# A written-out order for query batches 0 and 1 with the rest of the keys, and token sums of the values from ScalarE's accumulator

**Profiler page.** The page is one execution under the profiler, slowest core; times in us unless marked ns, Lnnn a source line. Parts: engine busy times, 40 slices in busy tenths (PEclk is TensorE's granted clock), DMA queues, the critical chain, the costliest instruction groups (busy, mean ns, idle before and its releaser), DMA issues.

```text
span 879.6 us, 17588 instructions
## 1 busy us (share of the span) xinstructions
PE 818.5 (93%) x6217; PEld 523.9 (60%) x6217; DVE 640.8 (73%) x1361; ACT 473.6 (54%) x792; POOL 477.8 (54%) x389
## 2 busy tenths in 40 slices
PE   6899999999999979958599999999999999999797
PEld 5445464645546445735357758668577586585564
DVE  5964737465463954584798998998998989989444
ACT  4754545636454454332385583783855846837432
POOL 2551524325152323254588596786886876857723
PEclk9989999999999989868799999999999999999999
DMA  8600000000000000113132251340431413403310
GB/s 318 190 1 25 25 1 24 0 24 0 24 24 0 1 1 2 25 36 82 24 79 56 58 122 21 66 107 12 95 78 48 115 22 78 108 12 82 69 31 25
DMA packets 83149, 46.41 MB, mean 53 GB/s; under 512 B 71874, under 2 KB 76554, under 8 KB 83106
## 3 DMA queue, kind: packets, MB, share of 16 engines
q1 hardware_dynamic: 83106, 45.84, 20.6%
HBM read 24.79 MB, written 4.25 MB: 33 GB/s over the span
## 4 chain that ended last, share of the span: by engine, by line
PE 33%; issue 23%; POOL 21%; DVE 17%; ACT 3%; DMA 1%; SPq 1%; POOLq 0%; DVEq 0%; ACTq 0%
PE bank L687 7%; PE bank L671 6%; POOL kexp L483 6%; POOL w L483 4%; POOL work L546 3%; POOL xhat L483 3%; PE bank L838 2%; DVE xhat L1536 2%; PE bank L936 2%; POOL rstd L487 2%; POOL wkp_s L483 1%; PE bank L709 1%; PE bank L918 1%; PE bank L903 1%; DVE featT L1789 1%
## 5 line engine op out<-in xcount | busy, mean ns | idle before, releaser
L483 POOL TENSOR_TENSOR kexp<-scores,kexp 128x1024 f16<-128x1024 f32 x32 | 70.0, 2186 | 115.7 <-ACT kexp L1213 115.7
L483 POOL TENSOR_TENSOR wkp_s<-sq_f,wkp_s 128x512 f16<-128x512 f32 x64 | 82.6, 1291 | 82.3 <-DVE wkp_s L1732 82.3
L1560 DVE TENSOR_REDUCE kdg<-sq_f 128x8 f32<-128x512 f32 x64 | 43.8, 684 | 86.5 <-ACT sq_f L1203 86.5
L838 PE MATMUL bank<-hT,wq_s 128*128 (+1 forms) x384 | 100.6, 402 | 0.1
L671 PE MATMUL bank<-wk_s,hT 128*128 128x512 f16 x384 | 93.9, 381 | 0.0
L671 PE MATMUL bank<-wkp_s,hT 128*128 128x512 f16 x384 | 93.3, 379 | 0.0
L687 PE MATMUL bank<-kexp,xhat 128*128 128x512 f16 x384 | 89.0, 379 | 2.1 <-POOL kexp L483 1.4
L918 PE MATMUL bank<-xhat,wi_s 128*128 128x512 f16 x336 | 81.7, 379 | 1.6 <-DVE hT L2027 1.6
L546 POOL TENSOR_TENSOR work<-work,qrec 128x512 f32<-128x512 f32 x64 | 69.9, 1092 | 18.8 <-DVE qrec L1771 18.8
L483 POOL TENSOR_TENSOR w<-work,w 128x512 f16<-128x512 f32 x64 | 73.6, 1155 | 9.2 <-ACT w L1286 9.2
L936 PE MATMUL bank<-wo_s,kexp 128*128 128x256 f16 x672 | 77.6, 273 | 0.0
(11 more groups left out here) (193 smaller groups left out, 1751.3 us busy)
## 6 DMA issues: line engine op xcount, KB each, us to landing
x_in<-in_L_attn_x SPq DMA_DIRECT2D x16, 512.0 KB, 3.5
work<-k_scratch SPq DMA_DIRECT2D x7, 512.0 KB, 4.0
out_x<-xhat SPq DMA_DIRECT2D x7, 512.0 KB
scores<-w SPq DMA_TRANSPOSE x128, 2.5
row_a<-rows_scratch SPq DMA_DIRECT2D x8, 256.0 KB, 3.4
hT<-in_wk_t SPq DMA_DIRECT2D x1, 1024.0 KB, 6.9
featT<-in_L_attn_Wk SPq DMA_DIRECT2D x1, 1024.0 KB, 8.9
kexp<-in_L_attn_Wq SPq DMA_DIRECT2D x1, 1024.0 KB, 8.0
```

The costliest lines, as they stand in the source:

```text
L483: return pool.tensor_tensor(out, value, hi, ALU.subtract)
L838: op = pe.matmul(bank[PROJ_BANKS[p % 2]][:, :], wq_s[:, st, c, p * P:(p + 1) * P], hT[:, b, mv, c, :], start=(a == 0 and c == 0), stop=(a ...
L1560: dve.tensor_reduce(kdg[s % 2][:, :], heads(sq_f[s % 2][:, :]), AX.X, ALU.add).then_inc(s_kdg, 1)
```

**Old kernel.**

| | us |
|---|---|
| time, median of 3 runs (lowest, highest) | 880.65 (878.26, 880.91) |
| the profiled execution's own time | 881.44 |
| its span in the trace | 879.6 |
| TensorE busy | 818.5 (93%) |
| VectorE busy | 640.8 (73%) |
| ScalarE busy | 473.6 (54%) |
| GpSimd busy | 477.8 (54%) |

**Computes.**

```python
B, T, D, H, DH, M = 8, 512, 256, 16, 64, 64   # x: (8, 512, 256) float32
def softmax_kernel(data, P, is_query):
    dd = einsum('bhnd,md->bhnm', dn * data, P)
    diag = sum(data * data, -1) * 0.5 * dn * dn
    mx = max(dd, -1) if is_query else max(dd)      # one maximum over all the keys
    return ratio * (exp(dd - diag - mx) + EPS)
...
sa, ca, ga, sb, cb, gb = (silu(c) @ wmod) in six parts
h = layernorm(x) * (1 + ca) + sa
q, k, v = h @ Wq, h @ Wk, h @ Wv
qp, kp = softmax_kernel(q, P, True), softmax_kernel(k, P, False)
k_cumsum = kp.sum(tokens)
D_inv = 1.0 / einsum('bhnm,bhm->bhn', qp, k_cumsum)
ctx = einsum('bhnm,bhne->bhme', kp, v)
x = x + ga * (einsum('bhme,bhnm,bhn->bhne', ctx, qp, D_inv) @ Wo + bo)
h = layernorm(x) * (1 + cb) + sb
x = x + gb * sum over 2 experts of val * (relu(h @ wi.T + (h @ A.T) @ Bm.T) @ wo.T)
```

**Patch.** Two things are changed. First, the token sums that the value projection needs: before, 16 matmuls of one column with x-hat per batch made them; after, ScalarE's copy that makes `h_f` also accumulates its sum over the tokens (`accum_out`), and one VectorE instruction takes the additive part off for all batches before the query phase. Second, the calls `iteration(0, ...rest=True)` and `iteration(1, ...)` are replaced on TensorE, ScalarE, VectorE and GpSimd by lists called `opening`, which hold the same steps for batches 0 and 1 in another order, with waits of their own. In them two of the four lower halves of the last batch's key features go from GpSimd to VectorE, and the copy of the context before the last moves to `opening` on VectorE. The lists of DMA issues keep their order. The functions called in the lists are those printed above; the diff shows the head of each list.

```diff
                 if p == 0:
-                    sp.wait_ge(s_y, 2 * b) if b else sp.wait_ge(s_kl, 4 * B)
+                    if b:
+                        sp.wait_ge(s_y, 2 * b)
+                    else:
+                        sp.wait_ge(s_kl, 4 * B - 2)
+                        sp.wait_ge(s_kl2, 2)
                 sp.wait_ge(s_wh, 8 * b + p + 1)
...
-                key_lower(LAST, q)
-            iteration(0, wrap=False, late=False)
-            iteration(1, late=False)
+            def opening():
+                key_lower(LAST, 1)
+                square_lower(0, 0)
+                square_lower(0, 1)
+                key_lower(LAST, 0)
+                square_lower(0, 2)
+                weight_float(0, 0)
+                square_lower(0, 3)
+                weight_lower(0, 0)
+                weight_float(0, 1)
+                weight_lower(0, 1)
+                square_lower(0, 4)
+                weight_float(0, 2)
+                weight_float(0, 3)
+                square_lower(0, 5)
+                weight_lower(0, 2)
+                weight_lower(0, 3)
...
+            opening()
...
-                if k == 0:
+                if k == 0 and not (isinstance(u, int) and u == LAST):
                     pe.wait_ge(s_kh, 4 * u + 4)
                     pe.wait_ge(s_xl, u + 1)
-                else:
...
-                    if k == 0 and mv == LO:
+                    if k == 0 and mv == LO and not (isinstance(u, int) and u == LAST):
...
-                            pe.matmul(bank[to][:, p:p + 1], kx[:, a, j, p * P:(p + 1) * P], ones[:, :], start=(a == HI and j == 0), stop=(a == LO and j == TC - 1))
-                for c in range(DC):
-                    for a in (HI, LO):
-                        for j in range(TC):
-                            op = pe.matmul(bank[to][:, PR + c:PR + c + 1], xhat2[par][:, a, j, c * P:(c + 1) * P], ones[:, :],
-                                           start=(a == HI and j == 0), stop=(a == LO and j == TC - 1))
+                            op = pe.matmul(bank[to][:, p:p + 1], kx[:, a, j, p * P:(p + 1) * P], ones[:, :], start=(a == HI and j == 0), stop=(a == LO and j == TC - 1))
                 op.then_inc(s_sum, 1)
...
+            def last_lowers():
+                pe.wait_ge(s_kh, 4 * B)
+                pe.wait_ge(s_xl, B)
+                pe.wait_ge(s_kl, 4 * B - 2)
+                pe.wait_ge(s_kl2, 2)
+
             def value_sums():
 
                 pe.wait_ge(s_sume, B)
+                pe.wait_ge(s_vin, 1)
...
-            def g_mm(b, k):
+            def g_mm(b, k, shared=True):
                 if k == 0:
                     pe.wait_ge(s_bd, b + 1)
-                    pe.wait_ge(s_sh, 8 * b + 4)
+                    if shared:
+                        pe.wait_ge(s_sh, 8 * b + 4)
                 elif k == 3:
...
-                if rest:
-                    k_rows()
...
-                if rest:
-                    value_sums()
-                    contexts(LAST, 5)
-                    k_all_turn()
-                    shift_row()
-                if att:
...
-            iteration(0, wrap=False, late=False, rest=True)
-            iteration(1, late=False)
+            def opening():
+                query_projection(0, 0)
+                query_projection(0, 1)
+                k_rows()
+                score(0, 0)
+                query_projection(0, 2)
+                diag(0, 0)
+                query_projection(0, 3)
+                diag(0, 1)
+                score(0, 1)
+                last_lowers()
+                features(LAST, 1, 0)
+                pe.wait_ge(s_krc, 2)
+                last_lowers()
+                sums(LAST, 1, 5)
+                features(LAST, 1, 1)
+                score(0, 2)
+                diag(0, 2)
+                features(LAST, 1, 2)
+                query_projection(0, 4)
+                features(LAST, 1, 3)
+                diag(0, 3)
+                score(0, 3)
+                pe.wait_ge(s_fte, 4 * LAST + 4)
+                pe.wait_ge(s_sume, B)
+                contexts(LAST, 5)
+                pe.wait_ge(s_krc, 2)
+                value_sums()
+                query_projection(0, 5)
+                score(0, 4)
+                pe.wait_ge(s_sh, 4)
+                g_mm(0, 0, shared=False)
+                query_projection(0, 6)
+                pe.wait_ge(s_ge, 2)
+                diag(0, 4)
+                query_projection(0, 7)
+                score(0, 5)
+                diag(0, 5)
+                query_projection(1, 0)
+                diag(0, 6)
+                score(0, 6)
+                pe.wait_ge(s_cxe, B)
+                g_mm(0, 1)
+                g_mm(0, 2)
+                score(0, 7)
+                diag(0, 7)
+                query_projection(1, 1)
+                query_projection(1, 2)
+                diag(1, 0)
+                score(1, 0)
+                pe.wait_ge(s_sve, 1)
+                k_all_turn()
+                g_mm(0, 3)
...
+            opening()
...
-            def h_copy(n, c, dst, src, first=False):
+            def h_copy(n, c, dst, src, first=False, sums=True):
                 if c == 0:
                     act.wait_ge(s_modc, n + 1)
                     if not first:
                         act.wait_ge(s_hT, 2 * n)
                 act.wait_ge(s_tr, 2 * n + c + 1)
                 act.activation(dst[HI][c], src[:, :], ACT.Identity, bias=mod_cur[:, c:c + 1], scale=mod_cur[:, 2 + c:3 + c]).then_inc(s_hh, 1)
-                act.activation(h_f[:, c, :], src[:, :], ACT.Identity, bias=mod_cur[:, c:c + 1], scale=mod_cur[:, 2 + c:3 + c]).then_inc(s_hh, 1)
+                act.activation(h_f[:, c, :], src[:, :], ACT.Identity, bias=mod_cur[:, c:c + 1], scale=mod_cur[:, 2 + c:3 + c],
+                               accum_out=hsum[:, c, bass.ds(n, 1)] if sums else None).then_inc(s_hh, 1)
...
-                h_copy(B + b, c, h2, bank[H2_BANKS[c]])
+                h_copy(B + b, c, h2, bank[H2_BANKS[c]], sums=False)
...
-            def key_exps():
-                for q in range(TC):
-                    key_exp(LAST, q)
-                    if q == 0:
-                        act.wait_ge(s_gm, 1)
-                        act.activation(scale_all[:, :], mref[:, :], ACT.Exp, bias=gmax[:, :]).then_inc(s_sc, 1)
+            def scale_factors():
+                act.wait_ge(s_gm, 1)
...
-            iteration(0, wrap=False, late=False, rest=True)
-            iteration(1, late=False)
+            def opening():
+                key_exp(LAST, 0)
+                scale_factors()
+                key_exp(LAST, 1)
+                projection_hi(0, 0)
+                square(0, 0)
+                projection_hi(0, 1)
+                square(0, 1)
+                key_exp(LAST, 2)
+                key_exp(LAST, 3)
+                query_exp(0, 0)
+                k_row_copy()
+                projection_hi(0, 2)
+                square(0, 2)
+                projection_hi(0, 3)
+                square(0, 3)
+                feature_copy(LAST, 0)
+                feature_copy(LAST, 1)
+                query_exp(0, 1)
+                feature_copy(LAST, 2)
+                query_exp(0, 2)
...
+            opening()
...
-                dve.wait_ge(s_ca, u + 1)
-                dve.tensor_copy(k_raw[:, u, :], bank[to][:, 0:PR])
-                at = v_in[:, :, 0, bass.ds(u, 1)]
-                dve.tensor_tensor(at, bank[to][:, PR:PR + DC].unsqueeze(2), ca_cur[:, :].unsqueeze(2), ALU.mult).then_inc(s_sume, 1)
+                dve.tensor_copy(k_raw[:, u, :], bank[to][:, 0:PR]).then_inc(s_sume, 1)
...
+            dve.wait_ge(s_hh, 4 * B)
+            dve.scalar_tensor_tensor(out=v_in[:, :, 0, :], in0=modT[:, :, 0:2].rearrange("p b c -> p c b"), scalar=-float(T), in1=hsum[:, :, :],
+                                     op0=ALU.mult, op1=ALU.add).then_inc(s_vin, 1)
             dve.wait_ge(s_nr, B)
             dve.tensor_reduce(gmax[:, :], mref[:, :], AX.X, ALU.max, negate=True).then_inc(s_gm, 1)
-            dve.wait_ge(s_cx, LAST)
-            for q in range(2):
-                for g in range(2):
-                    op = dve.tensor_copy(ctx_raw[g * DH:(g + 1) * DH, LAST - 1, 4 * q:4 * q + 4, :],
-                                         bank[(KF_BANK, KM_BANK)[q]][g * DH:(g + 1) * DH, :].rearrange("p (a m) -> p a m", m=P)[:, :, g * M:(g + 1) * M])
-            op.then_inc(s_cxe, 1)
+
+            def context_copy():
+                dve.wait_ge(s_cx, LAST)
+                for q in range(2):
+                    for g in range(2):
+                        op = dve.tensor_copy(ctx_raw[g * DH:(g + 1) * DH, LAST - 1, 4 * q:4 * q + 4, :],
+                                             bank[(KF_BANK, KM_BANK)[q]][g * DH:(g + 1) * DH, :].rearrange("p (a m) -> p a m", m=P)[:, :, g * M:(g + 1) * M])
+                op.then_inc(s_cxe, 1)
+
+            def key_lower(q):
+
+                dve.wait_ge(s_kh, 4 * LAST + q + 1)
```

(322 more changed lines are left out.)

42 lines of the change are left out of this document (2 added, 40 removed).

**After the run.** Change in run time: -3.6%.

The kernel takes 848.96 us (median of 4 runs, 846.15 to 850.16) where it took 880.31 us (4 runs, 878.26 to 880.91): 31.4 us less, a ratio of 0.9643 with a 95% interval of 0.9612 to 0.9675. The forecast was 861 us, with 851 as its lower end: the direction was right, the size was not.

What follows compares the result with a forecast made beforehand. The prediction took TensorE as the bound up to about 320 us and no full engine from 320 to 440 us. It summed 3.2 (sums) + 13 (idle time) + 4 (clock) = 20 us, so 861 us, likely between 851 and 872.

Steps and rivals of the forecast that it cites:

- The x-hat sums hold TensorE for 0.40 us per batch, 3.2 us in all: All eight batches: removing 16 one-column matmuls per batch, on the path, was to save 8 x 0.40 = 3.2 us.
- TensorE's idle time falls from 31 to 18 us: From 320 to 440 us: the new order was to cut TensorE's idle time, a gain of 13 us.
- VectorE's work as the floor of the stretch: From 320 to 440 us: VectorE's work, about 79 us with the added lower halves, was to be the floor.
- Fewer gaps give back a quarter of what the clock costs, 4 us: From 320 to 440 us: up to 16 us lost to TensorE's clock; fewer gaps were to return 4 us.
- The stalls named in the prediction: TensorE's waits for x-hat rows (9.2 us) and first cumulative sums (6.6 us), and VectorE's for key rows (8.8 us).
- Two lower halves on VectorE add 2.7 us to its work, which raises the floor: Last key batch: two lower halves, 2.1 us each on GpSimd, were to add about 2.7 us to VectorE.
- A fixed order on four engines makes each wait for a neighbour's late item: Opening: the strongest way to the other side, growing it by 10 us to end at 888 us; chance of slower 0.04.

**Why the prediction had the direction right and the size too small.**

- **Outcome and main cause.** The kernel went from 880.3 to 849.0 us, 31.4 us less, where 20 us less (861 us, at best 851) had been forecast. The main cause is the new order of the opening (from the first query projection to iteration 2): with the token sums made as before, the order alone took 851.7 us, 28.8 us less. What it does is to give VectorE other work where the old order let it wait. VectorE is busy for 85 us in both openings, in 129.4 us before and in 96.2 us after; its idle time fell from 44.0 to 11.3 us.
- **"The x-hat sums hold TensorE for 0.40 us per batch, 3.2 us in all": right.** With them put back into the kernel after it took 851.7 instead of 849.0 us, 2.8 us more, and the key phase 0.44 us more per batch.
- **"TensorE's idle time falls from 31 to 18 us": a step that failed, by 7 us.** The mechanism was right, but its size was guessed from TensorE's side, a part of its waits being taken as gone. The idle time fell from 31.2 to 10.9 us, 20.3 us instead of 13. The prediction named VectorE's work as the floor of the stretch (79 us in 120 us), and then did not use it: the room above that floor was 41 us, far more than 13. The new list came within 11 us of VectorE's busy time.
- **"Fewer gaps give back a quarter of what the clock costs, 4 us": the other step that failed, by more than 8 us, and not a term of its own.** The quarter had no row behind it. TensorE's busy time in the opening fell by 12.9 us, 0.4 us of it the sums and the rest with the granted clock, which rose from 0.83 to 0.98. What this is worth depends on the order. With 115 extra matmuls in the old order's waits, which raised the clock to 0.96, the other matmuls were busy some 10 us less, but the kernel took 877.0 us, 3.6 us less by the medians and 5.3 us by the ratio of the runs. Most of what the faster matmuls saved there was waited away. The new order could use more of it, since TensorE is busy there for 85 of 96 us, as VectorE is: 6.9 us of extra matmuls in it cost 4.3 us.
- **The stalls named in the prediction were a small part of the cause.** It put the long waits down to the first cumulative sums (6.6 us) and the x-hat rows (9.2 us) with the key rows behind them (8.8 us on VectorE). Taking the first away alone gave 878.6 us, as TensorE then waited 6.0 and 3.6 us at the next two places. Loading the key rows earlier alone gave 877.1 us. Both, with the clock held up as well, gave 873.5 us: a quarter of what the change gained by the medians, with VectorE still idle for 38.5 of 119.7 us.
- **"Two lower halves on VectorE add 2.7 us to its work, which raises the floor": about right on the cost, wrong on the worth.** It was counted as a loss. The two took 1.2 and 2.4 us. With both back on GpSimd, which made three in a row in 6.3 us, the kernel took 853.5 us, 4.5 us more, as TensorE waited 3.9 us for the last one before the keys' features.
- **"A fixed order on four engines makes each wait for a neighbour's late item": seen, but small.** The longest wait of TensorE in the new opening is 2.4 us, for a shift that VectorE makes. The first 21.1 us of iteration 2 became 23.6 us, 2.5 us given back, as VectorE is busy for 22.6 of them.
- **Open.** How the 28.8 us of the order divide over the single moves on the four lists was not measured beyond the parts above. That VectorE's time is what counts most was tried in the new order alone, where extra work on VectorE cost 7.1 us and extra work on TensorE 4.3 us; the same load in the old order was not run, so for the old order it rests on the idle times and on the three parts together. The medians differ by 31.4 us and the two traces by 35.2 us; 1.7 us of this is a stretch at half clock between 44 and 52 us after the start: the mean granted clock of these 8 us is 0.57 before and 0.79 after, which is 6.9 and 3.4 us at 1.2 GHz. It is too early for the new order to have caused it.

**What to carry to other kernels.**

Where no engine is full and the busiest one alternates with another, take the work of the engine that ends most of the waits, here VectorE's 85 us in 129 us, as the floor, and ask what independent work the order could put into its waits. The new order ended 11 us above that floor. The waits of the engine that waits for it were the poorer guide here: removing a long wait by itself moved a part of it to the next place. And where a start-up phase reuses the steady-state loop with parts switched off, try writing out its order by hand: the loop's order is made for three stages that overlap, and here, with one or two of them missing, that was worth 28.8 us.

**What the runs showed of the hardware.**

- **Extra matmuls in the gaps hold TensorE's clock up.** The opening of the old order ran at a mean granted clock of 0.83, between the two levels of 0.5 and 1.0 (1.2 and 2.4 GHz); with the waits filled by 115 matmuls, and nothing else changed, at 0.96. The Trainium skill, "TensorE: Matmul & The Clock Gate", section "HAM oscillation — how this bites in real kernels", says that gaps in TensorE's work bring the slow level back; this case agrees. In the old order that shortened the kernel by 3.6 us by the medians (5.3 us by the ratio of the runs), where the useful matmuls were busy some 10 us less.
- **A VectorE instruction on eight elements per partition can take 2 us.** Timeline of the kernel before, 319 to 329 us:

```profile
323.76 2.13 POOL L483 TENSOR_TENSOR kexp<-scores,kexp 128x1024 f16<-128x1024 f32 x1 [29.49 <-ACT kexp L1213]
...
323.90 2.01 DVE L1852 TENSOR_SCALAR scale_all<-scale_all 128x8 f32<-128x8 f32 x1 [1.16 <-ACT scale_all L1336]
...
326.20 2.05 DVE L1856 TENSOR_SCALAR k_all<-k_all 128x56 f32<-128x56 f32 x1
```

  The first two end at 325.9 us, and the third ran beside GpSimd's next instruction. In the kernel after both start ahead of GpSimd's instruction and take 0.17 and 0.19 us:

```profile
312.51 0.17 DVE L2064 TENSOR_SCALAR scale_all<-scale_all 128x8 f32<-128x8 f32 x1 [0.87 <-ACT scale_all L1468]
...
312.97 0.19 DVE L2068 TENSOR_SCALAR k_all<-k_all 128x56 f32<-128x56 f32 x1
...
314.69 2.12 POOL L490 TENSOR_TENSOR kexp<-scores,kexp 128x1024 f16<-128x1024 f32 x1 [24.47 <-ACT kexp L1348]
```

  The Trainium skill, "SBUF — State Buffer", section "SBUF: two separate sides", tells of a pair of ports that VectorE and GpSimd share as an exclusive lock: when a VectorE instruction needs that pair (in a two-port mode, or with two inputs in SBUF), whichever of the two starts first keeps it for its whole instruction and the other waits. The trace agrees in its times: the small one, which started 0.14 us later, ended when the large one did. These two instructions stand in the chain behind TensorE's first long wait of the old order (6.6 us), so by an estimate from these rows 3.7 us of that wait was this.
- **The accumulator of ScalarE is read by an instruction of its own**, 202 ns behind a copy of 773 ns of 128x512 elements. 16 matmuls of one column, 163 ns each as rows, held TensorE for 0.40 us, and 0.44 us per batch by the difference of two traces.
